# A scan stage in a hand-written order: clamp, delta and y a step sooner, copies of b over three steps, two diagonals together

## The chip, the cores and the metric

The kernel runs on one core of a Trainium2 chip. The metric is the device time of one execution in microseconds; the time of the kernel before is the median of three runs. One further execution was taken with the hardware profiler, and all rows below come from that one.

## The reference

A small language model tower over 2 x 2048 tokens: an embedding with running counts per skill, then a state-space block, then a routed feed-forward block, each on a layer norm of what stands before it. The stage at issue is the state-space scan. For each batch row (2) and direction (k = 0 forwards, k = 1 backwards), 128 channels with 16 states each are carried along 2048 positions:

```
delta = jax.nn.softplus(dts + dt_b[None, :, :, None])
def step(h, inp):
    dt, ut, bt, ct = inp
    h = jnp.exp(dt[..., None] * A) * h + (dt * ut)[..., None] * bt[:, :, None, :]
    y = jnp.einsum('bkdn,bkn->bkd', h, ct)
    return (h, y)
```

All of it is fp32. `dts`, `bt` and `ct` are linear in the block's input `u`.

## The kernel before

The stage is cut into 16 segments of 512 positions (NSEG = 16; s = 0 to 3 forwards and 4 to 7 backwards over the first batch row, 8 to 15 the same over the second), and each segment into 16 steps, one for each state n. Each engine runs its own queue strictly in the order in which the program writes it; the engines meet through semaphores alone. There is no planner: which step of which segment an instruction stands in is written out by hand, with `if n == ...`.

In one step n of segment s:

- ScalarE makes the decay exp(dl * A) of the next step, `decay` (L661), into one of two PSUM banks, so it can be one scan ahead.
- VectorE runs the recurrence over 512 positions, `scan` (L1034), on the decay and on the term (dt*u)*b, which lies in `hb` (the tile "big" of the rows).
- GpSimd multiplies two scanned states at a time with the C rows, `pair` (L511, 8 in a segment), and TensorE sums them over the states in one PSUM bank, `add_up` (L1363). The sums of pairs 6 and 7 of a segment are issued in steps 0 and 2 of the next.

Beside that, segment s prepares its followers:

- For s+1, TensorE makes the terms (dt*u)*b in four parts, `burst(s+1, i)` (L1342) at steps 0, 4, 9 and 13. A part fills four PSUM banks, and ScalarE copies these into `hb`, `copy_b(s+1, i, g)` (L645), at the steps that the table `copies` gives. A burst waits until all four copies of the one before it are done.
- For s+2, TensorE projects dt at step 1 (`dt`, L1247); VectorE clamps it (`clamped`, L954); ScalarE takes exp and ln (`softplus`, L598 and L600); VectorE forms delta (`delta`, L995); GpSimd multiplies delta with u (`gained`, L501, after pair 2); TensorE transposes this at step 11 (`du_t`, L1297); ScalarE copies it into `dut` (`copy_dut`, L635). Burst 3 writes the bank that this copy reads, so it waits for it.
- For s+2 also b: `diagonal` (L1010) builds three of four block diagonals on VectorE, the fourth is GpSimd's (L523). b comes from a transpose of saved rows (`turn_b`, then `save_b` on ScalarE), from a product (`b_t`, then `copy_bt`), or is brought back from SBUF (`bring_b`, L628). Where s+2 runs forwards, TensorE makes its C rows once delta is there (`c_rows`, L1258) and ScalarE copies them out (`copy_c`, L607).
- y of segment s-1 is taken out of its bank by ScalarE (`take_y`, L668), and only then may TensorE begin the sum of segment s there (`begin_y`, L1353 or L1355, at step 5).

The change touches the table `copies` (L80), the `softplus` helper and the step loop of ScalarE (L595, L720 on), and the step loop of VectorE (L1066 on).

Of the kernel before, what the change touches and what calls it, by code (L numbers as in the profile page):

```python
# [30 lines left out]
CQ = L // HC  # L31
# [34 lines left out]
def segment(s):  # L66

    b, r = divmod(s, K * CQ)
    k = r // CQ
    return b, k, b * CQ + (r if k == 0 else K * CQ - 1 - r)  # L70
# [12 lines left out]
def copies(s):  # L83

    if s == 0:
        at = {(0, 2): (0, 0, 0, 0), (0, 3): (2, 2, 2, 2), (1, 0): (4, 4, 5, 5), (1, 1): (7, 7, 8, 8),
              (1, 2): (10, 10, 11, 11), (1, 3): (14, 14, 15, 15)}
    elif s + 1 < NSEG:
        at = {(s + 1, 0): (1, 1, 2, 2)}
        at.update({(s + 1, i): (4 * i + 2, 4 * i + 2, 4 * i + 3, 4 * i + 3) for i in range(1, 4)})  # L90
    else:
        at = {}
    return [(n, t, i, g) for (t, i), steps in at.items() for g, n in enumerate(steps)]


def bass_lm_tower(nc, tok, tokrow, consts, constb, chan, tokm, projt, wint, convt, xbt, xct, xdt, dtw, alog, wout, wit,
# [13 lines left out]
    with ExitStack() as ctx:  # L110
# [432 lines left out]
        def _(act):  # L543
# [48 lines left out]
            act.preload_act_table_set("natural_log_exp_and_others")  # L592


            def softplus(s):  # L595

                act.wait_ge(x_min, s + 1)
                act.activation(xe[:], xe[:], ACT.Exp).then_inc(x_exp, 1)  # L598
                act.wait_ge(x_exp, s + 1)
                act.activation(xe[:], xe[:], ACT.Ln, bias=1.0).then_inc(x_ln, 1)  # L600

# [62 lines left out]
            def take_y(s):  # L664

                _, k, q = segment(s)
                act.wait_ge(sum_done, N * (s + 1))
                act.activation(ysv[:, q % CQ, :] if k == 0 else u[:, tokens(s)], ps[:, YB, :], ACT.Copy  # L668
                               ).then_inc(y_taken, 1)
# [36 lines left out]
                        act.wait_ge(q_w, q + 1)  # L706
                        act.activation(fa[:, q, :], ps[:, early_var[q], :], ACT.Relu, bias=chn("bi")).then_inc(q_f0, 1)

            softplus(0)
            copy_dut(0)  # L710
            softplus(1)
            act.wait_ge(neg_a, 1)
            act.wait_ge(eps_set, 1)
            for g in (0, 2):
# [6 lines left out]
            for s in range(NSEG):  # L721
                for n in range(N):
# [5 lines left out]
                        carry_on(s, 0)  # L728
                    if n == 1 and s == 0:
                        copy_dut(1)  # L730
                    if n == 4 and s > 0 and s % (2 * CQ) != CQ:
                        take_y(s - 1)
                    if n == (6 if s == 0 else 5) and s + 2 < NSEG:
                        softplus(s + 2)
                    if n == 10 and s + 2 < NSEG and segment(s + 2)[1] == 0:
                        copy_c(s + 2)
                    for step, t, i, g in copies(s):
                        if step == n:
                            copy_b(t, i, g)
                    if n == 9 and s + 2 < NSEG and brought(s + 2):  # L740
                        bring_b(s + 2)
                    if n == 12 and s + 2 < NSEG and by_rows(s + 2) and not brought(s + 2):
                        save_b(s + 2)
                    if n == 12 and 2 < s + 2 < NSEG and not by_rows(s + 2):
                        copy_bt(s + 2)
                    if n == 13 and s + 2 < NSEG:
                        copy_dut(s + 2)
                    if s == NSEG - 2 and n == 8:
                        act.wait_ge(bg_ready, 1)
# [61 lines left out]
        def _(dve):  # L811
# [254 lines left out]
            for s in range(NSEG):  # L1066
                for n in range(N):
                    scan(s, n)
                    if s == 0 and n < 4:
                        diagonal(1, n)  # L1070
                    if n == (5 if s == 0 else 3) and s + 2 < NSEG:
                        clamped(s + 2)
                    if n == (8 if s == 0 else 7) and s + 2 < NSEG:
                        delta(s + 2)
                    if s + 2 < NSEG and n == (11 if brought(s + 2) else 13):
                        diagonal(s + 2, 0)
                    if n > 13 and s + 2 < NSEG:
                        diagonal(s + 2, n - 13)
                    if s == NSEG - 1:
                        early(n)  # L1080

# [519 lines left out]
```

## Time and profile before

| | |
|---|---|
| median of 3 runs | 507.82 us (507.26 to 508.02) |
| profiled execution, its own time | 505.88 us |
| its span, first to last instruction | 504.20 us |
| TensorE matmul busy | 450.5 us, 89% |
| VectorE busy | 436.9 us, 87% |
| ScalarE busy | 388.4 us, 77% |
| GpSimd busy | 361.5 us, 72% |
| mean granted TensorE clock | 0.979 of full; 1.00 in every segment from 1 to 14 |

Engines stand as PE (TensorE; PEld its weight loads), DVE (VectorE), ACT (ScalarE), POOL (GpSimd) in the rows. An instruction's record runs a little into that of the next on the same engine, so the distance from start to start is the price in a full queue. A bracket at the end of a row gives the idle time of that engine just before it, and which instruction ended it. Segment 1 begins (scan 0) at 87.60 us, segment 14 at 392.76 us.

### The profile page before, as it was taken

How to read it: one execution, taken by the hardware profiler on the slowest of the kernel's cores; microseconds unless marked ns; L12 is line 12 of the kernel's file. 1: busy time of each engine (PE TensorE's matmuls, PEld its weight loads, DVE VectorE, ACT ScalarE, POOL GpSimd, SP SyncE). 2: the span in 40 equal slices, each digit the busy share in tenths (PEclk: the TensorE clock that was granted, in tenths of full speed). 3: DMA queues.
4: the chain of work that ended last, by engine and by line, in shares of the span. 5: the costliest groups of instructions: out<-in, count | busy, mean ns of one | idle time of the engine just before them, and what ended most of it. 6: DMA issues, size and time to landing. Idle time of an engine off the chain costs nothing.

```text
span 504.2 us, 7003 instructions
## 1 busy us (share of the span) xinstructions
PE 450.5 (89%) x2300; PEld 222.4 (44%) x2300; DVE 436.9 (87%) x503; ACT 388.4 (77%) x712; POOL 361.5 (72%) x197
## 2 busy tenths in 40 slices
PE   4693689999989899999999999989899898999996
PEld 3542344344434444444434344434344343366655
DVE  7997687989999999989898989999999989847555
ACT  3474688889898888888898989898888887855530
POOL 0353266888989899888888888989899987744200
PEclk9996779999999999999999999999999999999999
DMA  8505624445536444545555545646444555354201
GB/s 267 164 1 177 255 90 166 173 166 174 198 142 244 146 188 167 209 172 174 208 198 199 194 187 194 225 161 241 156 178 166 204 214 209 116 173 133 73 12 42
DMA packets 24146, 85.16 MB, mean 169 GB/s; under 512 B 3629, under 2 KB 13998, under 8 KB 15662
## 3 DMA queue, kind: packets, MB, share of 16 engines
q1 hardware_dynamic: 22082, 81.31, 45.1%
q0 software_dynamic: 1152, 3.15, 2.2%
q10 hardware_dynamic: 876, 0.26, 0.3%
q8 instruction: 18, 0.29, 0.2%
q14 instruction: 18, 0.15, 0.1%
HBM read 80.90 MB, written 3.80 MB: 168 GB/s over the span
## 4 chain that ended last, share of the span: by engine, by line
PE 55%; DVE 17%; POOL 10%; ACT 10%; issue 6%; DMA 1%; SPq 0%; POOLq 0%; DVEq 0%; ACTq 0%
PE ps L1363 28%; PE ps L1342 10%; POOL big L511 8%; DVE big L1034 7%; PE ps L1440 5%; ACT big L645 4%; ACT ps L661 4%; POOL du L501 2%; DVE xe L954 2%; DVE big L843 2%; PE ps L1258 2%; PE ps L1297 2%; PE ps L1449 1%; PE ps L1381 1%; PE ps L1372 1%
## 5 line engine op out<-in xcount | busy, mean ns | idle before, releaser
L511 POOL TENSOR_TENSOR big<-big 128x1024 f32<-128x1024 f32 x128 | 300.6, 2362 | 42.3 <-DVE big L1034 39.7
L1363 PE MATMUL ps<-big,cf 128*128 128x512 f32 x512 | 240.4, 604 | 10.9 <-POOL big L511 10.9
L1034 DVE TENSOR_TENSOR_SCAN big<-ps,carry,big 128x512 f32<-128x512 f32 x192 | 236.7, 1269 | 15.5 <-ACT ps L661 14.3
L661 ACT ACTIVATE ps<-dl,na 128x512 f32<-128x512 f32 x256 | 176.7, 698 | 25.7 <-DVE big L1034 24.5
L645 ACT ACTIVATE big<-ps 128x512 f32<-128x512 f32 x252 | 135.9, 596 | 22.1 <-PE ps L1342 22.0
L1363 PEld LDWEIGHTS ps<-big,cf 128*128 128x128 f32 x512 | 91.9, 190 | 126.0 <-issue 94.6
L1342 PE MATMUL ps<-bd,dut 32*128 32x256 f32 x1024 | 76.2, 412 | 9.0 <-issue 3.5
L1034 DVE TENSOR_TENSOR_SCAN big<-ps,big 128x512 f32<-128x512 f32 x64 | 75.7, 1212 | 9.6 <-ACT ps L661 9.1
L1342 PEld LDWEIGHTS ps<-bd,dut 32*128 32x128 f32 x1024 | 48.4, 190 | 58.2 <-issue 31.8
L501 POOL TENSOR_TENSOR du<-dl,u 128x512 f32<-128x512 f32 x15 | 19.1, 1271 | 25.4 <-DVE dl L995 25.4
L1010 DVE TENSOR_TENSOR bd<-ps,cf 128x512 f32<-128x512 f32 x50 | 33.1, 666 | 1.8 <-PE ps L1342 1.8
L1088 DVE TENSOR_TENSOR big<-ps,bg 128x512 f32<-128x512 f32 x16 | 11.0, 686 | 17.3 <-PE ps L1440 17.3
L391 POOL DMA_DIRECT2D big<-wsum x24 | 13.2, 552 | 15.9 <-issue 15.9
L1440 PEld LDWEIGHTS ps<-big 128*128 128x128 f32 x192 | 22.1, 192 | 3.6 <-issue 3.6
L1440 PE MATMUL ps<-big 128*128 128x64 f32 x192 | 22.7, 275 | 0.0
L1247 PE MATMUL ps<-u,wdt 128*128 128x512 f32 x32 | 18.9, 675 | 0.2 <-ACT u L588 0.2
L1297 PE MATMUL ps<-cf,du 128*128 128x128 f32 x64 | 10.5, 288 | 6.6 <-DVE du L1058 6.6
L494 POOL TENSOR_TENSOR big<-big,si 128x512 f32<-128x512 f32 x8 | 11.0, 1412 | 6.8 <-issue 6.8
L403 POOL CAST big<-f 128x384 bf16<-128x384 f32 x1 | 1.4, 1353 | 19.2 <-DVE f L902 19.2
L523 POOL TENSOR_TENSOR bd<-bts,cf 128x512 f32<-128x512 f32 x14 | 14.9, 1063 | 0.0
L635 ACT ACTIVATE dut<-ps 128x512 f32<-128x512 f32 x16 | 9.6, 601 | 5.8 <-PE ps L1297 5.8
L1353 PE MATMUL ps<-u,dcen 128*128 128x512 f32 x16 | 9.4, 674 | 3.9 <-ACT ysv L668 3.4
(188 smaller groups left out, 357.5 us busy)
## 6 DMA issues: line engine op xcount, KB each, us to landing
big<-crow SPq DMA_DIRECT2D x64, 1024.0 KB, 4.7
big<-wsum SPq DMA_DIRECT2D x24, 128.0 KB, 2.1
big<-wsum POOLq DMA_DIRECT2D x24, 128.0 KB, 2.4
big<-tokrow SPq DMA_DIRECT2D x2, 1024.0 KB, 6.7
big<-wr SPq DMA_DIRECT2D x1, 2048.0 KB, 11.7
wsum<-big SPq DMA_DIRECT2D x1, 2048.0 KB, 7.6
wes<-wsum SPq DMA_DIRECT2D x16, 128.0 KB, 4.2
h_t<-z SPq DMA_DIRECT2D x8, 128.0 KB, 2.2
```

What stands on the lines that cost most here:

```text
L501: pool.tensor_tensor(du[:, s % 2, :], dl[:, s % 3, :], u[:, tokens(s)], ALU.mult).then_inc(x_du, 1)
L511: pool.tensor_tensor(pv[:, at % NPV], hb[:, s % 2, 2 * j:2 * j + 2, :], cr[:, blk % NCR, n:n + 2, :], ALU.mult).then_inc(p_done, 1)
L523: pool.tensor_tensor(bd[:, TB - 1], by_32.unsqueeze(2).to_broadcast([128, N, PG]), con("id32").unsqueeze(1).to_broadcast([128, N, PG]), AL ...
L645: act.activation(b_room(t, i, g), b_bank(g), ACT.Copy).then_inc(b_copied, 1)
L661: act.activation(ps[:, AB + st % NA, :], dl[:, s % 3, :], ACT.Exp, scale=na[:, k * N + n:k * N + n + 1]).then_inc(a_ready, 1)
L1010: dve.tensor_tensor(bd[:, i], b_cols(s, i).unsqueeze(2).to_broadcast([128, N, PG]), con("id32").unsqueeze(1).to_broadcast([128, N, PG]), A ...
L1034: dve.tensor_tensor_scan(h, way(ps[:, AB + st % NA, :]), h, initial, ALU.mult, ALU.add).then_inc(scan_done, 1)
L1247: pe.matmul(ps[:, dt_bank[s], :], wdt[:, segment(s)[1], :], u[:, tokens(s)], start=True, stop=True).then_inc(x_ready, 1)
L1297: m = pe.transpose(ps[:, dut_bank[s], i * 128:(i + 1) * 128], du[:, s % 2, i * 128:(i + 1) * 128], con("ident"))
L1342: m = pe.matmul(ps[:, PB + g, k * NH * PG:(k + 1) * NH * PG], dut[rows, t % 2, blk, :], bd[rows, blk, ns].rearrange("p n t -> p (n t)"), s ...
L1363: pe.matmul(ps[:, YB, :], con("cen128"), pv[:, at % NPV, w, :], start=False, stop=stop).then_inc(sum_done, 1)
L1440: m = pe.matmul(ps[:, bank, g * TG:(g + 1) * TG], experts_of(q)[:, g, l, :], src[:, p, g * TG:(g + 1) * TG], start=True, stop=True)
```

## The change

Times of the steps are counted in n. In segments s >= 1:

| step | before | after |
|---|---|---|
| clamp of s+2, after scan | 3 | 2 |
| take_y of s-1 | 4 | 3 |
| exp / ln of s+2 | 5 / 5 | 4 / 5 |
| delta of s+2, after scan | 7 | 6 |
| copies of part 1 (four banks) | 6, 6, 7, 7 | 6, 6, 7, 8 |
| copy_c of s+2 | 10 | 9 |
| copies of part 2 | 10, 10, 11, 11 | 10, 11, 11, 12 |
| copy_dut of s+2 | 13 | 12 |
| diagonals 0, 1, 2 of s+2, after scan | 13 (11 where b is brought), 14, 15 | 13, 13, 15 |

Parts 0 and 3 are copied as before. Within step 12, `save_b` or `copy_bt` now stand ahead of the copy of b, and `copy_dut` after it. In segment 0 only the diagonals' steps change.

```
-        at = {(s + 1, 0): (1, 1, 2, 2)}
-        at.update({(s + 1, i): (4 * i + 2, 4 * i + 2, 4 * i + 3, 4 * i + 3) for i in range(1, 4)})
+        at = {(s + 1, 0): (1, 1, 2, 2), (s + 1, 1): (6, 6, 7, 8), (s + 1, 2): (10, 11, 11, 12),
+              (s + 1, 3): (14, 14, 15, 15)}
...
-                    if n == 4 and s > 0 and s % (2 * CQ) != CQ:
+                    if n == 3 and s > 0 and s % (2 * CQ) != CQ:
                         take_y(s - 1)
+                    if n == (6 if s == 0 else 4) and s + 2 < NSEG:
+                        softplus_exp(s + 2)
                     if n == (6 if s == 0 else 5) and s + 2 < NSEG:
-                        softplus(s + 2)
-                    if n == 10 and s + 2 < NSEG and segment(s + 2)[1] == 0:
-                        copy_c(s + 2)
-                    for step, t, i, g in copies(s):
-                        if step == n:
-                            copy_b(t, i, g)
+                        softplus_ln(s + 2)
                     if n == 9 and s + 2 < NSEG and brought(s + 2):
                         bring_b(s + 2)
+                    if n == (10 if s == 0 else 9) and s + 2 < NSEG and segment(s + 2)[1] == 0:
+                        copy_c(s + 2)
                     if n == 12 and s + 2 < NSEG and by_rows(s + 2) and not brought(s + 2):
                         save_b(s + 2)
                     if n == 12 and 2 < s + 2 < NSEG and not by_rows(s + 2):
                         copy_bt(s + 2)
-                    if n == 13 and s + 2 < NSEG:
+                    for step, t, i, g in copies(s):
+                        if step == n:
+                            copy_b(t, i, g)
+                    if n == (13 if s == 0 else 12) and s + 2 < NSEG:
                         copy_dut(s + 2)
...
-                    if n == (5 if s == 0 else 3) and s + 2 < NSEG:
+                    if n == (5 if s == 0 else 2) and s + 2 < NSEG:
                         clamped(s + 2)
-                    if n == (8 if s == 0 else 7) and s + 2 < NSEG:
+                    if n == (8 if s == 0 else 6) and s + 2 < NSEG:
                         delta(s + 2)
-                    if s + 2 < NSEG and n == (11 if brought(s + 2) else 13):
+                    if n == 13 and s + 2 < NSEG:
                         diagonal(s + 2, 0)
-                    if n > 13 and s + 2 < NSEG:
-                        diagonal(s + 2, n - 13)
+                        diagonal(s + 2, 1)
+                    if n == 15 and s + 2 < NSEG:
+                        diagonal(s + 2, 2)
```

## Rows read from the trace of the kernel before

**Rows 1.** The page, part 4: the chain that ended last, by engine.

```profile
PE 55%; DVE 17%; POOL 10%; ACT 10%; issue 6%; DMA 1%; SPq 0%; POOLq 0%; DVEq 0%; ACTq 0%
```

**Rows 2.** Windows, segments 1, 6 to 9: length, then each engine's busy time, instructions.

```profile
228.65:252.75 24.10, 22.97 (x111) 10.19 (x110) 22.45 (x23) 21.18 (x40) 20.96 (x11) 1.00 0.52 188
...
sum 120.61, PE 115.18 PEld 51.21 DVE 111.27 ACT 106.65 POOL 104.72; mean PE 23.04 PEld 10.24 DVE 22.25 ACT 21.33 POOL 20.94
```

**Rows 3.** The same for segments 2 to 5 and 10 to 13.

```profile
134.42:157.65 23.23, 21.40 (x105) 9.86 (x104) 22.23 (x23) 20.63 (x40) 20.95 (x11) 1.00 0.50 181
...
sum 184.55, PE 170.90 PEld 79.08 DVE 176.62 ACT 163.07 POOL 167.51; mean PE 21.36 PEld 9.89 DVE 22.08 ACT 20.38 POOL 20.94
```

**Rows 4.** Waits, 87.6 to 392.76: who for whom, total us, times, longest.

```profile
DVE big L1034 <- ACT ps L661: 16.3, 38, 1.1
POOL du L501 <- DVE dl L995: 11.1, 13, 0.9
```

**Rows 5.** Timeline of TensorE in segment 3: start, length, engine, line, operation, idle before.

```profile
135.84 1.15 PE L1342 MATMUL ps<-bd,dut 32*128 32x256 f32 x16
136.91 1.13 PE L1247 MATMUL ps<-u,wdt 128*128 128x512 f32 x2
137.88 1.88 PE L1363 MATMUL ps<-big,cf 128*128 128x512 f32 x4
...
150.09 1.98 PE L1363 MATMUL ps<-big,cf 128*128 128x512 f32 x4 [1.23 <-POOL big L511]
```

**Rows 6.** Timeline of VectorE in segment 3.

```profile
138.78 1.28 DVE L1034 TENSOR_TENSOR_SCAN big<-ps,carry,big 128x512 f32<-128x512 f32 x1 [0.74 <-ACT ps L661]
139.98 0.73 DVE L954 TENSOR_SCALAR xe<-ps,ch 128x512 f32<-128x512 f32 x1
140.63 3.62 DVE L1034 TENSOR_TENSOR_SCAN big<-ps,carry,big 128x512 f32<-128x512 f32 x3
...
145.65 0.72 DVE L995 SCALAR_TENSOR_TENSOR dl<-ps,ch,xe 128x512 f32<-128x512 f32 x1
...
155.29 0.67 DVE L1010 TENSOR_TENSOR bd<-ps,cf 128x512 f32<-128x512 f32 x1
```

**Rows 7.** Timeline of ScalarE in segment 3.

```profile
137.08 1.09 ACT L645 ACTIVATE big<-ps 128x512 f32<-128x512 f32 x2 [0.67 <-PE ps L1342]
138.05 0.69 ACT L661 ACTIVATE ps<-dl,na 128x512 f32<-128x512 f32 x1
138.67 1.08 ACT L645 ACTIVATE big<-ps 128x512 f32<-128x512 f32 x2
...
142.56 0.61 ACT L598 ACTIVATE xe<-xe 128x512 f32<-128x512 f32 x1
```

**Rows 8.** Timeline of GpSimd in segment 3.

```profile
146.46 1.27 POOL L501 TENSOR_TENSOR du<-dl,u 128x512 f32<-128x512 f32 x1 [0.85 <-DVE dl L995]
147.70 9.29 POOL L511 TENSOR_TENSOR big<-big 128x1024 f32<-128x1024 f32 x4
```

**Rows 9.** Timeline of TensorE in segment 7.

```profile
229.38 1.15 PE L1342 MATMUL ps<-bd,dut 32*128 32x256 f32 x16
...
235.06 1.12 PE L1355 MATMUL ps<-ysv,cf 128*128 128x512 f32 x2 [0.56 <-ACT u L668]
...
239.98 1.07 PE L1258 MATMUL ps<-u,xcb 128*64 128x512 f32 x2 [0.36 <-DVE dl L995]
...
246.25 0.66 PE L1297 MATMUL ps<-cf,du 128*128 128x128 f32 x4
...
248.78 1.15 PE L1342 MATMUL ps<-bd,dut 32*128 32x256 f32 x16 [0.16 <-issue]
```

**Rows 10.** Timeline of ScalarE in segment 7.

```profile
243.11 0.58 ACT L607 ACTIVATE cst<-ps 64x512 f32<-64x512 f32 x1
```

**Rows 11.** Timeline of VectorE in segment 7.

```profile
245.84 1.28 DVE L1034 TENSOR_TENSOR_SCAN big<-ps,carry,big 128x512 f32<-128x512 f32 x1 [1.04 <-ACT ps L661]
```

**Rows 12.** Timeline of TensorE in segment 15.

```profile
421.66 1.12 PE L1355 MATMUL ps<-ysv,cf 128*128 128x512 f32 x2 [1.01 <-ACT u L668]
```

More of the change, by code:

```diff
@@ L592, in _, with softplus_exp, softplus_ln @@
             act.preload_act_table_set("natural_log_exp_and_others")
-            def softplus(s):
+            def softplus_exp(s):
                 act.wait_ge(x_min, s + 1)
                 act.activation(xe[:], xe[:], ACT.Exp).then_inc(x_exp, 1)
+            def softplus_ln(s):
                 act.wait_ge(x_exp, s + 1)
@@ L707, in early @@
                         act.activation(fa[:, q, :], ps[:, early_var[q], :], ACT.Relu, bias=chn("bi")).then_inc(q_f0, 1)
-            softplus(0)
+            softplus_exp(0)
+            softplus_ln(0)
             copy_dut(0)
-            softplus(1)
+            softplus_exp(1)
+            softplus_ln(1)
             act.wait_ge(neg_a, 1)
```

## The prediction

> **What bounds the kernel now.** I read the page's chain of waits first, then the busy time by segment, then the waits, and then one segment on each engine in order of time. The chain [rows 1] is shared by all the engines: TensorE holds 55%, yet VectorE, GpSimd and ScalarE each hold 10 to 17%. So no engine is simply full; the segments run at the pace of a loop that passes through four in-order queues.
>
> I cut the scan stage at the starts of scan 0 of each segment. From segment 1 to segment 13, where the change works in full, there are two kinds. In five (s = 1, 6, 7, 8, 9; segment s+2 runs forwards, so C rows are made and copied) the total is 120.61 us, 24.12 each, TensorE busy 23.04, VectorE 22.25 [rows 2]. In the other eight (s = 2 to 5 and 10 to 13) it is 184.55 us, 23.07 each, with VectorE the fullest at 22.08 and TensorE at 21.36 [rows 3]. ScalarE and GpSimd have more room. So the first kind is 1.1 us above its fullest engine and the second 1.0 us: 120.61 - 115.18 + 184.55 - 176.62 = 13.4 us is all that reordering could give there.
>
> The waits say where that room is: VectorE waits 16.3 us for decays from ScalarE, and GpSimd 11.1 us, 13 times, for delta [rows 4].
>
> I follow segment 3 with T0 = 136.99, the end of the burst at step 0 [rows 5]. ScalarE copies two banks, makes decay(3), and scan 3 starts at T0+1.79 after 0.74 us idle [rows 6, 7]. Only after scan 3 comes the clamp (T0+2.99), so exp and ln come late (exp at T0+5.57), and delta starts at T0+8.66 [rows 6, 7]. GpSimd, done with pair 2 at T0+8.6, idles 0.85 for delta, multiplies du until 147.73, and then runs four pairs without a gap [rows 8]. TensorE idles 1.23 before the next sum, add_up 3 [rows 5]; that sum, the transposes of du, add_up 4, burst 3, two more sums and the next burst 0 follow one another up to T0+23.23, the segment's length [rows 3]. So in the second kind, delta's lateness sets the loop. In segment 7, of the first kind, TensorE's own queue sets it, with three holes: 0.56 until y was taken, 0.36 until delta, 0.16 at burst 3 behind the copy of dut [rows 9]; VectorE idles 1.04 at scan 11, because copy_c and two copies of b stand before that decay [rows 10, 11].
>
> **The change part by part.** Nothing is removed or added; every step keeps its instruction and its DMA queues are untouched. All the terms are waits.
>
> Clamp after scan 2. It needs dt, which ends at T0+1.05 [rows 5]. Its record is 0.73 [rows 6], some 0.65 before the next scan can start (139.98 to 140.63 in the same group), so scan 3 could start at T0+1.75 to 1.80; decay(3) holds it until T0+1.79 anyway. The clamp moves into a hole that is there already: 0.65 us of VectorE for nothing. If the hole shrinks because VectorE falls behind, the clamp costs 0.65 again, but then VectorE is the bound and has saved the hole.
>
> take_y, exp, ln. On ScalarE decay(4) ends at T0+3.3; take_y needs add_up 7 of the segment before, which ends at 139.76 = T0+2.77 [rows 5], so it does not wait and ends at T0+3.9. At 0.6 for take_y, exp and ln, as exp's record has it, decay(5) is there at T0+4.55, exp by T0+5.15, decay(6) at T0+5.84, ln by 6.4 [rows 7]; scans 4, 5, 6 start at T0+3.4, 4.6, 5.9 (some 1.18 us apart; [rows 6] give (3.62 - 1.28)/2 = 1.17). With take_y done at T0+3.9 TensorE's begin_y need not wait for its bank, since burst 1, ahead of it, ends no sooner (0.1 and 1.1 after add_up 7, so T0+3.9): its wait, 0.56 in segment 7, is gone [rows 9].
>
> Delta after scan 6 is then made from T0+7.1 to 7.8, 1.6 us sooner. GpSimd's du starts when pair 2 ends, T0+8.3, no more at T0+9.47: 1.2 us sooner, and with it pair 3, add_up 3, du's transposes, add_up 4, burst 3 and the next burst 0, since they follow without a gap. The loop would be 23.23 - 1.2 = 22.0. **Next late** is VectorE: its busy time in this segment is 22.23 [rows 3]. I add 0.3 for decays that still come 0.1 us late behind the copies (my walk has that at scans 5 and 13): 22.4 a segment.
>
> Copies of b over three steps. Two copies cost 0.97 us between decays (137.08 to 138.05) and a decay 0.62 (138.05 to 138.67), against a scan of 1.18 [rows 7]; so a step with two copies loses 0.4 and a step with one gains. In parts 1 and 2 the pattern becomes 2-1-1 and 1-2-1. With copy_c (0.58, [rows 10]) a step earlier, decay(11) follows copy_c alone. The 1.04 at scan 11 [rows 11] goes; about 0.25 comes back at scan 13, where g1, g2 stand before decay(13). Part 1's last copy ends at about T0+10.15, and burst 2 wants it at T0+10.25: cover of 0.1, where now it is 0.7. Without it each 0.1 us delays burst 2 and all behind it on TensorE by 0.1.
>
> copy_dut at step 12 is the one **new wait with something behind it**: ScalarE now stands before decay(14) until the transposes of du are done, and scan 14 waits for that decay. In segment 3 these follow add_up 3 (152.07) and take some 0.6 [rows 5, 9], so T0+15.7 today and 14.5 then; the copy is reached at T0+15.3, so no wait. In segment 7 they end today at 246.91 = T0+16.4 (its burst 0 ends at 230.53, [rows 9]); the holes of 0.36 and 0.56 taken off leave T0+15.5. In return burst 3 loses its 0.16.
>
> Two diagonals together after scan 13: a record of 0.67 each as before [rows 6], some 0.6 from start to start, scan 14 0.6 later and scan 15 not; GpSimd's pair 7 needs both scans, so nothing. They are also the cover for copy_dut: scan 14 is wanted at T0+17.2 instead of 16.0. The diagonal that stands after scan 11 where b is brought back is in nobody's way later: it is read in the next segment.
>
> The sum. First kind: TensorE without its holes, 24.10 - 0.56 - 0.36 - 0.16 = 23.02 in segment 7 [rows 2, 9], near its busy mean of 23.04; I take 23.15, so 120.61 - 5 x 23.15 = 4.9 us. Second kind: 184.55 - 8 x 22.4 = 5.3. In the last two segments only take_y and the copies move; begin_y of segment 15 waits 1.01 for take_y [rows 12], most of it met later by a wait for other work; 0.6 for both. Together 10.8 us. The profiled execution takes 505.88 (span 504.20 and 1.68 around it), so 495.1; the median of the runs is 507.82, 1.94 above, and carries over: **497.0 us**.
>
> **The rivals.** (a) ScalarE becomes the pace: it is busy 21.33 of 24.12 in the first kind [rows 2], and in order. If decays stay late by 0.4 to 0.5 per segment where I put 0.1 to 0.3, half the sum is left: 4 to 7 us, 501 to 504. For it: nearly every stall of VectorE is charged to a decay. Against: ScalarE still idles 0.67 for a burst in the very segment [rows 7].
>
> (b) The waits only change place: add_up still waits for GpSimd, since its pairs wait for scans too. Then 0 to 1 us: 507.8. Against: four pairs ran without a gap, so GpSimd was late through delta alone. The change's doing nothing where the clamp only waits for dt at the head of VectorE's queue ends here too.
>
> (c) **Slower**: copy_dut at the head of ScalarE. It decides from where the transposes end later than about T0+16.0 (scan 14 wanted at 17.2, less the copy and decay(14), 0.6 each); today they end at 16.4 in segment 7. If du does not come sooner, each segment pays 0.4 and more, and scan 14 with all of the next segment follows: 13 x 0.4 = 5 us, 513. The Trainium skill (TensorE: Matmul & The Clock Gate, Architectural detail: the array is 16× 32×32, not 1× 128×128) calls ScalarE's and VectorE's queues strict FIFO; by that rule decay(14) cannot pass, which is this rival. The trace agrees: before the copy at 137.08 ScalarE stood idle 0.67 with decay(3) behind it [rows 7]. Against it: x_delta is 1.6 us sooner by my walk.
>
> (d) More than the sum: both kinds come down to the busy times, 13.4 and 1 at the end: 493.4.
>
> **How the numbers follow.** The walk, 9 to 12.5 us saved (495.3 to 498.8): 0.62. (a) 0.19, (b) 0.07, (c) 0.06, (d) 0.06. Point: 497.0. The range leaves out (b), (c) and the ends of (a) and (d): 494.3 to 503.5. A measurement here can tell 0.2%, 1.0 us: faster 0.62 + 0.19 + 0.06 = 0.87, same 0.07, slower 0.06.
>
> **What would show it.** Right: scan 3's wait filled by the clamp, GpSimd's du straight after pair 2, begin_y and C rows on TensorE without a hole, VectorE's stall at scan 11 below 0.3, segments near 23.1 and 22.4. Wrong: a new wait of ScalarE for du's transposes, burst 2 waiting for the copy of part 1's fourth bank, or VectorE's wait for decays still above 10 us in segments 1 to 13.

## The result, and the profile after

The changed kernel takes 490.75 us, median of 6 runs (489.43 to 491.76), beside 507.91 for the kernel before (6 runs, 505.73 to 508.28): ratio 0.9671, interval 0.9648 to 0.9694. I had forecast 497.0 and 494.3 to 503.5; the time lies below that range. The profiled execution takes 489.43 (span 487.8), against 505.88 (span 504.20): 16.4 us gone from the span where my sum had 10.8.

The chain that ended last, by engine, in the kernel after (beside [rows 1]):

```profile
PE 58%; DVE 23%; ACT 8%; POOL 6%; issue 3%; DMA 1%; SPq 0%; POOLq 0%; DVEq 0%; ACTq 0%
```

TensorE and VectorE together went from 72% to 81%, GpSimd and ScalarE from 20% to 14%.

The windows of the kernel after, cut as in [rows 2] and [rows 3]. First segment 7 and the sum of segments 1, 6, 7, 8, 9, then segments 3 and 4 and the sum of segments 2 to 5 and 10 to 13. Columns: start and end, length, then busy time and instructions of PE, PEld, DVE, ACT, POOL, then granted clock and DMA.

```profile
221.29:244.12 22.83, 22.78 (x111) 10.15 (x110) 22.23 (x22) 20.93 (x40) 20.96 (x11) 1.00 0.52 198
...
sum 114.10, PE 113.90 PEld 50.77 DVE 110.32 ACT 104.72 POOL 104.77; mean PE 22.78 PEld 10.15 DVE 22.06 ACT 20.94 POOL 20.95
...
132.23:154.27 22.04, 21.52 (x106) 9.74 (x105) 22.04 (x22) 20.53 (x39) 20.90 (x11) 1.00 0.52 186
154.27:175.69 21.42, 20.89 (x110) 9.87 (x109) 21.16 (x23) 19.32 (x37) 20.94 (x11) 1.00 0.52 189
...
sum 176.57, PE 172.35 PEld 78.84 DVE 175.26 ACT 163.12 POOL 167.37; mean PE 21.54 PEld 9.85 DVE 21.91 ACT 20.39 POOL 20.92
```

Read length against busy time. With C rows TensorE is busy 22.78 of 22.82 on average; in the other kind VectorE is busy 21.91 of 22.07. The time went out of these segments: 120.61 - 114.10 = 6.5 us of the five, 184.55 - 176.57 = 8.0 us of the eight, and 1.9 us of what lies outside them (0.3 in segment 0, 1.5 in segment 14, 0.2 behind it).

Waits of VectorE from segment 1 to 13, kernel after (beside [rows 4]; total, times, longest):

```profile
DVE big L1041 <- ACT ps L664: 4.2, 15, 0.4
```

16.3 us in 38 waits became 4.2 us in 15. The row of GpSimd waiting for delta, 11.1 us, is no longer there.

Now segment 3, to be read with T0 = 133.08 + 1.15 = 134.23, the end of its burst 0. Timeline of VectorE, ScalarE, GpSimd and TensorE in the kernel after (start, length, engine, line, operation, idle before):

```profile
132.23 3.62 DVE L1041 TENSOR_TENSOR_SCAN big<-ps,carry,big 128x512 f32<-128x512 f32 x3
135.77 0.73 DVE L961 TENSOR_SCALAR xe<-ps,ch 128x512 f32<-128x512 f32 x1
136.41 4.83 DVE L1041 TENSOR_TENSOR_SCAN big<-ps,carry,big 128x512 f32<-128x512 f32 x4
141.16 0.73 DVE L1002 SCALAR_TENSOR_TENSOR dl<-ps,ch,xe 128x512 f32<-128x512 f32 x1
141.80 8.43 DVE L1041 TENSOR_TENSOR_SCAN big<-ps,carry,big 128x512 f32<-128x512 f32 x7
150.14 1.26 DVE L1017 TENSOR_TENSOR bd<-ps,cf 128x512 f32<-128x512 f32 x2
...
137.47 0.61 ACT L671 ACTIVATE ysv<-ps 128x512 f32<-128x512 f32 x1
138.56 0.65 ACT L598 ACTIVATE xe<-xe 128x512 f32<-128x512 f32 x1
139.08 0.71 ACT L664 ACTIVATE ps<-dl,na 128x512 f32<-128x512 f32 x1
...
149.30 0.60 ACT L638 ACTIVATE dut<-ps 128x512 f32<-128x512 f32 x1
...
142.56 1.27 POOL L501 TENSOR_TENSOR du<-dl,u 128x512 f32<-128x512 f32 x1
143.79 9.29 POOL L511 TENSOR_TENSOR big<-big 128x1024 f32<-128x1024 f32 x4
...
133.08 1.15 PE L1350 MATMUL ps<-bd,dut 32*128 32x256 f32 x16
146.19 1.98 PE L1371 MATMUL ps<-big,cf 128*128 128x512 f32 x4 [0.48 <-POOL big L511]
155.13 1.15 PE L1350 MATMUL ps<-bd,dut 32*128 32x256 f32 x16
```

None of the VectorE rows carries a bracket: no idle is left on it in this segment. The clamp stands after scan 2 in the place of the old 0.74 us hole [rows 6]; delta starts at T0+6.93, du at T0+8.33 without a wait, four pairs follow, and the copy of dut (T0+15.07) does not wait. Burst 0 to burst 0 is 22.05 us, where it was 23.23.

Segment 7, with C rows: TensorE, then VectorE, kernel after (beside [rows 9] and [rows 11]); the last line is VectorE's in the kernel before, where it stands right behind [rows 11]:

```profile
222.29 1.15 PE L1350 MATMUL ps<-bd,dut 32*128 32x256 f32 x16
227.35 1.12 PE L1363 MATMUL ps<-ysv,cf 128*128 128x512 f32 x2
231.84 1.07 PE L1266 MATMUL ps<-u,xcb 128*64 128x512 f32 x2
240.41 1.15 PE L1350 MATMUL ps<-bd,dut 32*128 32x256 f32 x16
245.12 1.15 PE L1350 MATMUL ps<-bd,dut 32*128 32x256 f32 x16
...
237.21 1.28 DVE L1041 TENSOR_TENSOR_SCAN big<-ps,carry,big 128x512 f32<-128x512 f32 x1 [0.23 <-ACT ps L664]
238.79 1.28 DVE L1041 TENSOR_TENSOR_SCAN big<-ps,carry,big 128x512 f32<-128x512 f32 x1 [0.30 <-ACT ps L664]
...
247.42 1.28 DVE L1034 TENSOR_TENSOR_SCAN big<-ps,carry,big 128x512 f32<-128x512 f32 x1 [0.30 <-ACT ps L661]
```

All three holes of TensorE are closed: no bracket before begin_y, before the C rows or before burst 3. VectorE's stall of 1.04 us is down to 0.23, at the same scan; counted from scan 0 of the segment it is scan 12, where my forecast says scan 11. The 0.30 at scan 13 behind it is not new: the kernel before has it too.

### The profile page after: what moved, and what is told of

Its sections match the earlier page's. It is cut to its first block, busy times and chain, and to the rows that moved or that the text cites. A ratio compares the mean times of both kernels' runs of the same rounds, so it can differ in the third digit from the quotient of the medians.

```text
span 487.8 us, 7003 instructions
## 1 busy us (share of the span) xinstructions
PE 450.0 (92%) x2300; PEld 221.3 (45%) x2300; DVE 434.7 (89%) x503; ACT 386.1 (79%) x712; POOL 361.4 (74%) x197
## 4 chain that ended last, share of the span: by engine, by line
PE 58%; DVE 23%; ACT 8%; POOL 6%; issue 3%; DMA 1%; SPq 0%; POOLq 0%; DVEq 0%; ACTq 0%
PE ps L1371 28%; DVE big L1041 12%; PE ps L1350 10%; POOL big L511 6%; PE ps L1448 6%; ACT big L648 5%; ACT ps L664 2%; DVE bd L1017 2%; DVE big L850 2%; PE ps L1266 2%; PE ps L1305 1%; PE ps L1457 1%; PE ps L1389 1%; DMA big<-tokrow 1%; PE ps L1380 1%
## 5 line engine op out<-in xcount | busy, mean ns | idle before, releaser
L1041 DVE TENSOR_TENSOR_SCAN big<-ps,carry,big 128x512 f32<-128x512 f32 x192 | 233.6, 1266 | 5.2 <-ACT ps L664 4.5
L648 ACT ACTIVATE big<-ps 128x512 f32<-128x512 f32 x252 | 139.2, 597 | 20.1 <-PE ps L1350 19.4
L1041 DVE TENSOR_TENSOR_SCAN big<-ps,big 128x512 f32<-128x512 f32 x64 | 74.6, 1208 | 5.8 <-ACT ps L664 5.0
L1017 DVE TENSOR_TENSOR bd<-ps,cf 128x512 f32<-128x512 f32 x50 | 32.1, 671 | 1.6 <-PE ps L1350 1.6
L391 POOL DMA_DIRECT2D big<-wsum x24 | 13.2, 551 | 15.9 <-issue 15.9
L1305 PEld LDWEIGHTS ps<-cf,du 128*128 128x128 f32 x64 | 7.7, 146 | 11.6 <-issue 10.9
```

Of the source, the lines that this page charges most:

```text
L648: act.activation(b_room(t, i, g), b_bank(g), ACT.Copy).then_inc(b_copied, 1)
L1017: dve.tensor_tensor(bd[:, i], b_cols(s, i).unsqueeze(2).to_broadcast([128, N, PG]), con("id32").unsqueeze(1).to_broadcast([128, N, PG]), A ...
L1041: dve.tensor_tensor_scan(h, way(ps[:, AB + st % NA, :]), h, initial, ALU.mult, ALU.add).then_inc(scan_done, 1)
L1305: m = pe.transpose(ps[:, dut_bank[s], i * 128:(i + 1) * 128], du[:, s % 2, i * 128:(i + 1) * 128], con("ident"))
```

## The experiments

Three questions were open: which part brings the time, why the parts bring more than my sum, and what holds the segments where they now stand. Segment 0 differs between executions of one kernel (last section), so parts are compared by the ratio to the kernel before and by the lengths of segments 1 to 14 in the profiled execution, cut at VectorE's scan 0.

| kernel | ratio (interval) | five with C rows | other eight | segment 14 |
|---|---|---|---|---|
| before | 1 | 120.61 | 184.55 | 21.69 |
| after | 0.9671 (0.9648 to 0.9694) | 114.10 | 176.57 | 20.21 |
| u_dt_chain | 0.9937 (0.9914 to 0.9960) | 119.54 | 184.25 | 20.80 |
| u_y | 0.9776 (0.9749 to 0.9803) | 117.73 | 177.16 | 20.60 |
| u_copies | 0.9743 (0.9716 to 0.9770) | 115.28 | 178.23 | 20.51 |
| u_late | 0.9722 (0.9679 to 0.9766) | 114.90 | 177.89 | 20.43 |
| u_diag | 0.9674 (0.9645 to 0.9704) | 114.12 | 176.85 | 20.39 |
| o_dt_chain | 0.9883 (0.9847 to 0.9918) | 119.62 | 179.21 | 21.65 |
| o_dt_y | 0.9760 (0.9717 to 0.9802) | 115.42 | 178.51 | 21.30 |
| o_copies | 0.9966 (0.9938 to 0.9994) | 119.55 | 184.17 | 21.34 |
| less_dve | 0.9663 (0.9622 to 0.9704) | 114.41 | 176.36 | 21.01 |
| less_pe | 0.9609 (0.9565 to 0.9653) | 112.39 | 176.47 | 20.22 |
| less_pe5 | 0.9615 (0.9572 to 0.9657) | 112.98 | 175.72 | 20.17 |
| less_dve_pe5 | 0.9613 (0.9572 to 0.9653) | 112.39 | 174.66 | 20.92 |

Labels with u_ are the kernel after with one part undone, those with o_ the kernel before with parts added, those with less_ the kernel after with work left out.

**One part undone.** u_dt_chain puts the clamp, exp and delta back:

```diff
-                    if n == (6 if s == 0 else 4) and s + 2 < NSEG:
+                    if n == (6 if s == 0 else 5) and s + 2 < NSEG:
                         softplus_exp(s + 2)
...
-                    if n == (5 if s == 0 else 2) and s + 2 < NSEG:
+                    if n == (5 if s == 0 else 3) and s + 2 < NSEG:
                         clamped(s + 2)
-                    if n == (8 if s == 0 else 6) and s + 2 < NSEG:
+                    if n == (8 if s == 0 else 7) and s + 2 < NSEG:
                         delta(s + 2)
```

> The changed kernel with the clamp back after scan 3, exp and ln both back in step 5, delta back after scan 7; copies of b, copy_c, copy_dut, y and diagonals as in the changed kernel. Theory A (delta's lateness set the segments without C rows, order of the copies those with): the idle time of GpSimd for delta and the stall at scan 3 come back, 0.8 to 1.1 us in each of eight segments and 0.2 to 0.5 in each of five, so 8 to 11 us slower than the changed kernel, about 500. Rival B (the copies and copy_c held the decays up, and the clamp chain only followed): at most 3 us slower, below 494.

Measured: 504.59 us. In ratio, (0.9937 - 0.9671) x 507.9 = 13.5 us of the 17 are lost. The old stalls of GpSimd (0.85, [rows 8]) and of VectorE (0.74, [rows 6]) are back (timeline of segment 3, GpSimd and VectorE, of this kernel):

```profile
148.44 1.27 POOL L501 TENSOR_TENSOR du<-dl,u 128x512 f32<-128x512 f32 x1 [0.85 <-DVE dl L1002]
...
140.77 1.28 DVE L1041 TENSOR_TENSOR_SCAN big<-ps,carry,big 128x512 f32<-128x512 f32 x1 [0.75 <-ACT ps L664]
```

So most of the gain needs delta's earlier start: 13.5 us, where I had expected 8 to 11.

u_y takes y out at step 4 again:

```diff
-                    if n == 3 and s > 0 and s % (2 * CQ) != CQ:
+                    if n == 4 and s > 0 and s % (2 * CQ) != CQ:
                         take_y(s - 1)
```

> The changed kernel with take_y back in step 4, now beside exp. Theory A: TensorE's hole before begin_y comes back, which counts only where TensorE is the bound, 0.5 us in each of five segments with C rows and in segment 5, and ScalarE's step 4 holds decay, y and exp, 1.6 us against a scan of 1.2, another 0.1 to 0.3 in eleven segments: 3 to 6 us slower than the changed kernel. Rival (y is covered anyway): within 1 us.

Measured: 496.77 us, 5.3 us lost by the ratio, 3.6 of it in the five segments with C rows, as TensorE's hole before begin_y is back (timeline of TensorE in segment 7 of this kernel):

```profile
232.76 1.13 PE L1363 MATMUL ps<-ysv,cf 128*128 128x512 f32 x2 [0.64 <-ACT u L671]
```

u_copies puts the copies of parts 1 and 2 of b back, two and two:

```diff
-        at = {(s + 1, 0): (1, 1, 2, 2), (s + 1, 1): (6, 6, 7, 8), (s + 1, 2): (10, 11, 11, 12),
-              (s + 1, 3): (14, 14, 15, 15)}
+        at = {(s + 1, 0): (1, 1, 2, 2)}
+        at.update({(s + 1, i): (4 * i + 2, 4 * i + 2, 4 * i + 3, 4 * i + 3) for i in range(1, 4)})
```

> The changed kernel with the copies of parts 1 and 2 back two and two over two steps each (steps 6, 6, 7, 7 and 10, 10, 11, 11); all the rest as changed. Theory A: decays come late only where copy_c or copy_dut stands near, 0.3 to 0.6 us in each of the five segments with C rows and 0 to 0.2 in the others, so 2 to 4 us slower than the changed kernel. Rival B: 8 to 10 us slower. Rival C (spreading is idle detail): within 0.5 us.

Measured: 495.05 us, 3.7 us lost by the ratio, inside what was expected.

u_late puts copy_c back to step 10 and copy_dut to step 13:

```diff
-                    if n == (10 if s == 0 else 9) and s + 2 < NSEG and segment(s + 2)[1] == 0:
+                    if n == 10 and s + 2 < NSEG and segment(s + 2)[1] == 0:
                         copy_c(s + 2)
...
-                    if n == (13 if s == 0 else 12) and s + 2 < NSEG:
+                    if n == 13 and s + 2 < NSEG:
                         copy_dut(s + 2)
```

> The changed kernel with copy_c back in step 10 (ahead of that step's one copy) and copy_dut back in step 13. Theory: the hole of TensorE at burst 3 comes back, 0.16 to 0.23 us, and the decay of scan 12 waits behind copy_c and a copy; the segments with C rows take 23.0 to 23.3, the others 22.0 to 22.3; 1 to 3 us slower than the changed kernel. Rival (copy_c and copy_dut are what the copies' spreading needs, so most of its gain goes): 4 us slower and more.

Measured: 492.97 us, 2.6 us lost by the ratio, whose interval overlaps that of the kernel after; segments 1 to 13 are longer by 0.80 + 1.32 = 2.1 us. u_diag puts the diagonals back to one after each scan:

```diff
-                    if n == 13 and s + 2 < NSEG:
+                    if s + 2 < NSEG and n == (11 if brought(s + 2) else 13):
                         diagonal(s + 2, 0)
-                        diagonal(s + 2, 1)
-                    if n == 15 and s + 2 < NSEG:
-                        diagonal(s + 2, 2)
+                    if n > 13 and s + 2 < NSEG:
+                        diagonal(s + 2, n - 13)
```

> The changed kernel with the diagonals back in their steps (after scan 11 or 13, then 14 and 15). Theory A: same instructions on VectorE, the decay of scan 14 waits behind the copy of du's transposes with 0.6 us less cover; where that decay is 0.2 to 0.6 late it costs that, so 0 to 5 us slower, and most where VectorE is the bound. Rival (the order of diagonals means nothing): within 0.5 us.

Measured: 491.38 us, nothing that can be told from the kernel after. Its 0.3 us in segments 1 to 13 rests on one profile and is left at that.

Undone singly, the parts cost 13.5 + 5.3 + 3.7 + 2.6 = 25 us: far more than the 17 that all of them bring together. They share what they remove.

**Parts alone.** o_dt_chain is the kernel before with the clamp after scan 2, exp at step 4, ln at step 5 and delta after scan 6, and nothing else:

```diff
+                    if n == (6 if s == 0 else 4) and s + 2 < NSEG:
+                        softplus_exp(s + 2)
                     if n == (6 if s == 0 else 5) and s + 2 < NSEG:
-                        softplus(s + 2)
+                        softplus_ln(s + 2)
...
-                    if n == (5 if s == 0 else 3) and s + 2 < NSEG:
+                    if n == (5 if s == 0 else 2) and s + 2 < NSEG:
                         clamped(s + 2)
-                    if n == (8 if s == 0 else 7) and s + 2 < NSEG:
+                    if n == (8 if s == 0 else 6) and s + 2 < NSEG:
                         delta(s + 2)
```

> The kernel before with only the clamp after scan 2, exp in step 4, ln in step 5 and delta after scan 6; copies, copy_c, copy_dut, y and diagonals as before. Theory A: the eight segments without C rows gain most of theirs, 0.6 to 0.9 us each, the five others 0.2 to 0.4: 6 to 9 us faster than before. Rival B (ScalarE's copies set the pace): at most 3 us faster.

Measured: 501.45 us, 5.9 us faster by the ratio, just under what was expected. The other eight gain 184.55 - 179.21 = 5.3 us, the five with C rows only 1.0. Why only 1.0, the timeline of segment 7 of this kernel tells (TensorE, then VectorE):

```profile
232.37 1.12 PE L1362 MATMUL ps<-ysv,cf 128*128 128x512 f32 x2 [0.90 <-ACT u L671]
...
236.86 1.07 PE L1265 MATMUL ps<-u,xcb 128*64 128x512 f32 x2
...
242.72 1.28 DVE L1041 TENSOR_TENSOR_SCAN big<-ps,carry,big 128x512 f32<-128x512 f32 x1 [1.34 <-ACT ps L664]
```

The hole before the C rows is gone, as I had it, but the one before begin_y grew from 0.56 to 0.90 and VectorE's stall from 1.04 to 1.34 [rows 9, 11]. One hole closed, another grew on the same queue.

o_dt_y is o_dt_chain with y taken out at step 3 as well:

```diff
-                    if n == 4 and s > 0 and s % (2 * CQ) != CQ:
+                    if n == 3 and s > 0 and s % (2 * CQ) != CQ:
                         take_y(s - 1)
```

> The kernel before with the clamp after scan 2, exp in step 4, ln in step 5, delta after scan 6, and take_y in step 3; copies of b, copy_c, copy_dut and diagonals as before. Theory (TensorE's holes add up in the segments with C rows, and the earlier clamp alone only moved the hole of the C rows to begin_y): of the holes 0.56, 0.36 and 0.16 only the last is left, so these five segments take 22.8 + 0.2 = 23.0 to 23.4 us each, 115 to 117 together against 119.6 without the y; the other eight 178 to 179; segments 1 to 13 together 293 to 296, 11 us faster than before. Rival (the copies in the way of decay(11) hold these segments): the five stay above 118.5.

Measured: 495.05 us, segments 115.42 and 178.51. TensorE in segment 7 of this kernel:

```profile
230.53 1.13 PE L1362 MATMUL ps<-ysv,cf 128*128 128x512 f32 x2
235.01 1.07 PE L1265 MATMUL ps<-u,xcb 128*64 128x512 f32 x2
243.82 1.15 PE L1349 MATMUL ps<-bd,dut 32*128 32x256 f32 x16 [0.17 <-issue]
```

Both holes are closed; only burst 3's 0.17 behind the late copy of dut is left, which the full change takes too. So delta's chain and y's step together bring 12.2 us of the 17 by the ratio; y's step brings 119.62 - 115.42 = 4.2 us in the five segments with C rows, once delta is early. It wasn't tried without delta.

o_copies is the kernel before with the copies over three steps, copy_c at step 9 and copy_dut at step 12, which stands behind step 12's copies of b as in the change:

```diff
-        at = {(s + 1, 0): (1, 1, 2, 2)}
-        at.update({(s + 1, i): (4 * i + 2, 4 * i + 2, 4 * i + 3, 4 * i + 3) for i in range(1, 4)})
+        at = {(s + 1, 0): (1, 1, 2, 2), (s + 1, 1): (6, 6, 7, 8), (s + 1, 2): (10, 11, 11, 12),
+              (s + 1, 3): (14, 14, 15, 15)}
...
-                    if n == 10 and s + 2 < NSEG and segment(s + 2)[1] == 0:
-                        copy_c(s + 2)
-                    for step, t, i, g in copies(s):
-                        if step == n:
-                            copy_b(t, i, g)
...
+                    if n == (10 if s == 0 else 9) and s + 2 < NSEG and segment(s + 2)[1] == 0:
+                        copy_c(s + 2)
...
-                    if n == 13 and s + 2 < NSEG:
+                    for step, t, i, g in copies(s):
+                        if step == n:
+                            copy_b(t, i, g)
+                    if n == (13 if s == 0 else 12) and s + 2 < NSEG:
                         copy_dut(s + 2)
```

> The kernel before with only the copies of parts 1 and 2 over three steps, copy_c in step 9, copy_dut in step 12 and the order inside step 12; clamp, exp, ln, delta, y and diagonals as before. Theory A: the segments without C rows stay at 23.2 us or lose up to 0.3 (copy_dut waits for du's transposes, which come no sooner), those with C rows gain 0.3 to 0.8: from 1 us slower to 4 us faster than before. Rival B: 8 us faster and more.

Measured: 505.16 us, 1.7 us faster by the ratio. The eight stay at 23.0 each; the five gain 1.1 us together, less than expected. The holes of 0.56 and 0.36 in TensorE's queue [rows 9] are both still there (over segments 1 to 13, 2.2 us in 4 waits and 1.6 in 5, as before), and with them the pace.

**What holds the segments now.** My forecast said that VectorE is late next. less_dve makes the first two diagonals of segments 2 to 15 for one of the 16 states, 1.0 us of VectorE's time in each segment:

```diff
-                dve.tensor_tensor(bd[:, i], b_cols(s, i).unsqueeze(2).to_broadcast([128, N, PG]),
...
+                w = N if s < 2 or i == 2 else 1
+                dve.tensor_tensor(bd[:, i, 0:w], b_cols(s, i)[:, 0:w].unsqueeze(2).to_broadcast([128, w, PG]),
...
```

> The changed kernel with the first two block diagonals of segments 2 to 15 built for one state of 16 only, so b of the other states is wrong there: some 1.0 us of VectorE's work per segment is left out and nothing else. Theory A (VectorE is the bound of segments 2, 3, 10, 11 and 13 after the change, TensorE of those with C rows and of segment 5, GpSimd of 4 and 12): the five fall by 0.6 to 1.0 us to GpSimd's 21 to 21.4, the others by less than 0.2: 2.5 to 5 us faster than the changed kernel. Rival (a loop through all queues still sets the pace): within 1 us.

Measured: 490.94 us, no change. Window of segment 3, then rows of its VectorE and TensorE, of this kernel:

```profile
134.75:156.80 22.05, 21.53 (x106) 9.73 (x105) 21.47 (x22) 20.31 (x39) 20.90 (x11) 1.00 0.53 191
...
153.46 0.26 DVE L1018 TENSOR_TENSOR bd<-ps,cf 128x32 f32<-128x32 f32 x2
...
149.50 1.98 PE L1372 MATMUL ps<-big,cf 128*128 128x512 f32 x4 [0.47 <-POOL big L511]
```

The two diagonals take 0.26 in place of 1.26, yet the segment is 22.05 long, against 22.04. "VectorE alone is the bound" falls.

The lengths need a second cut here. Between two scan 0s of VectorE, the other lengths of this kernel do move: segment 4 goes from 21.42 to 21.98, segment 5 from 22.72 to 22.24. Between two burst 0s of TensorE none of the 13 moves by more than 0.03 us. Where VectorE has room, its scan 0 slides against TensorE's queue, and the cut at scan 0 then takes time from one segment and gives it to its neighbour. So from here on I give both.

The next suspect was the loop of my walk (delta, du, pair 3, add_up, transposes, burst 3, two sums, burst 0), which I had put at 22.0. less_pe5 leaves out one of the two sums of pair 5, which stands near its end; less_dve_pe5 leaves out this and the diagonals' part:

```diff
                 pe.wait_ge(p_done, at + 1)
+                if j == 5:
+                    pe.matmul(ps[:, YB, :], con("cen128"), pv[:, at % NPV, 0, :], start=False, stop=False
+                              ).then_inc(sum_done, 2)
+                    return
                 for w in range(2):
```

> The changed kernel with one of the two sums of pair 5 left out in every segment, so y lacks one state: 0.9 us of TensorE's work, and this one lies in the loop (between burst 3 and the next burst 0). Theory D (in the segments without C rows VectorE and the loop through GpSimd and TensorE stand at the same 22.05 us, so neither alone moves the time): segments 2, 3, 10 and 11 stay within 0.1 us of 22.0 to 22.2; those with C rows, where TensorE is the bound, fall by 0.4 to 0.8. Rival (the loop alone is the bound there): segments 2, 3, 10, 11 fall to 21.3.

Measured: 488.22 us; segments 2, 3, 10 and 11 stay at 22.01 to 22.02 (by burst 0 at 22.34, 22.02, 22.34, 22.02), the five with C rows fall by 1.1 together (1.7 by burst 0), less than the expectation. In segment 3 VectorE is now busy for the whole length (window of this kernel):

```profile
136.19:158.20 22.01, 20.97 (x103) 9.26 (x103) 22.01 (x22) 20.53 (x39) 20.90 (x11) 1.00 0.52 187
```

> Both left out: the first two diagonals of segments 2 to 15 built for one state of 16 only (1.0 us of VectorE), and one of the two sums of pair 5 (0.9 us of TensorE, in the loop); b and y are wrong there. Theory D: only now do segments 2, 3, 10 and 11 fall, by 0.6 to 0.9 us, to 21.2 to 21.4, near GpSimd's 20.95; segments 1 to 13 together 6 to 9 us below the changed kernel's 290.7. Rival (GpSimd, or ScalarE's copies, was the bound at 22.05): they stay above 21.8.

Measured: 487.72 us. By scan 0, segments 2, 3, 10, 11 are 21.47, 21.98, 21.50, 21.97, as if two of the four had fallen by 0.7; by burst 0 they are 21.98, 22.00, 21.96, 21.98, and all four fall by 0.1 or less. Segments 1 to 13 lose 3.6 us, not the 6 to 9 expected, 2.5 of it by burst 0 in the five with C rows. Window of segment 3, then TensorE's burst 0 of segments 2, 3 and 4, its sum before the last of these, and GpSimd, of this kernel:

```profile
132.63:154.61 21.98, 20.93 (x103) 9.27 (x102) 21.43 (x23) 20.32 (x39) 20.96 (x11) 1.00 0.52 188
...
112.22 1.15 PE L1351 MATMUL ps<-bd,dut 32*128 32x256 f32 x16
134.20 1.15 PE L1351 MATMUL ps<-bd,dut 32*128 32x256 f32 x16
156.20 1.15 PE L1351 MATMUL ps<-bd,dut 32*128 32x256 f32 x16
...
154.28 1.98 PE L1376 MATMUL ps<-big,cf 128*128 128x512 f32 x4 [0.52 <-POOL big L511]
...
144.90 11.73 POOL L511 TENSOR_TENSOR big<-big 128x1024 f32<-128x1024 f32 x5
```

VectorE is busy 21.43 and TensorE 20.93 of 21.98, and TensorE waits for GpSimd's pairs, five of which run without a gap. So in those four segments VectorE's full queue (22.01 to 22.04), the loop over TensorE (22.05) and one over GpSimd (21.98) stand within 0.1 us of each other; taking one away shows the next. The first shows in less_pe5, where VectorE is never idle, and the second in less_dve, where VectorE has 0.6 us of room and the length stays; that the third is GpSimd's is read from this trace alone, as no kernel here gives GpSimd less to do.

less_pe does in pair 1 what less_pe5 does in pair 5 (`if j == 1:` in the same lines).

> The changed kernel with one of the two sums of pair 1 left out in every segment, so y lacks one state: 0.9 us of TensorE's work per segment is left out and nothing else. Theory A: the five segments with C rows and segment 5 fall by 0.4 to 0.8 us, to VectorE's 22.1 to 22.3, the others by less than 0.1: 2 to 4.5 us faster than the changed kernel. Rival (TensorE is no bound, its full look is the modelled ends): within 0.5 us.

Measured: 488.05 us. The five with C rows fall by 1.7 us (2.0 by burst 0). By scan 0 segment 8 even gains 0.07; by burst 0 all five fall, segments 1, 6 and 7 by 0.4, segment 8 by 0.55, segment 9 by 0.2. So TensorE's queue holds them, though they do not give back all that was taken out. Segment 5, which the expectation counted with them, does not fall (22.71, by burst 0 22.23), so another limit holds it.

**The risk of the copy of dut.** The third rival of my forecast was ScalarE standing at copy_dut with decay(14) behind it. dut_11 sets that copy one step sooner than the change does:

```diff
-                    if n == (13 if s == 0 else 12) and s + 2 < NSEG:
+                    if n == (13 if s == 0 else 11) and s + 2 < NSEG:
                         copy_dut(s + 2)
```

> The changed kernel with copy_dut one step sooner still, at the end of step 11: ScalarE then stands at the head of its queue until du's transposes are done, with decay(13) behind it. In segment 3 these end at 148.6 and decay(13) now starts at 148.2, in segment 7 at 238.8 against 238.1. Theory (the slower rival's mechanism, price by queue order): decay(13) comes 1.0 us later in segments without C rows, 1.2 in those with them, of which scan 13 shows 0.6 to 1.2: 5 to 13 us slower than the changed kernel. Rival (covered): within 1 us.

Measured: 502.15 us, ratio 0.9888 (0.9846 to 0.9930): 11.0 us slower than the change by the ratio; segments 1 to 13 are 301.88 in place of 290.67. Segment 3 of this kernel, ScalarE and VectorE:

```profile
154.91 0.60 ACT L638 ACTIVATE dut<-ps 128x512 f32<-128x512 f32 x1 [0.32 <-PE ps L1305]
...
156.12 1.28 DVE L1041 TENSOR_TENSOR_SCAN big<-ps,carry,big 128x512 f32<-128x512 f32 x1 [0.91 <-ACT ps L664]
```

The copy waits 0.32 for the transposes, the decay behind it is late, VectorE stands 0.91 at scan 13. That stall is there in all 13 segments, 0.91 to 1.74 us, 15.9 together, where the change has 1.6 at this scan; segments 1 to 13 lose 11.2. The mechanism is real; step 12 stands one step clear of it.

**A version to beat both.** Segment 0 keeps copy_c at step 10. better puts it at the end of segment 0's step 11:

```diff
-                    if n == (10 if s == 0 else 9) and s + 2 < NSEG and segment(s + 2)[1] == 0:
+                    if n == 9 and 0 < s < NSEG - 2 and segment(s + 2)[1] == 0:
                         copy_c(s + 2)
...
+                    if n == 11 and s == 0:
+                        copy_c(2)
```

> The changed kernel with copy_c of segment 0 at the end of step 11 instead of ahead of the copies of step 10. There ScalarE stands 1.77 us for the C rows, which TensorE makes behind a burst, with that burst's copies and decay(12) behind the wait, and scan 12 waits 2.27 us. Moved, the copies and decay(12) come 1.3 us sooner, burst 3 some 0.9: segment 0 shorter by 0.8 to 1.2 us, all others as they are; 490.75 less 1.0. Rival: the wait moves to the transposes that need the C rows, and nothing is gained.

Measured: 491.5 us, ratio 0.9684 (0.9648 to 0.9720), no gain: by scan 0, segment 0 is 0.6 shorter and segment 1 0.75 longer, and together they take 54.0 us as in the change (53.9). From burst 2 of segment 0, ahead of the edit's place, to burst 0 of segment 1 it is 11.7 us where the change has 12.0, so at most 0.3 of the 0.8 to 1.2 expected came. As the rival had it, TensorE now waits for that copy before the transposes of the C rows in segment 0 (timeline of this kernel):

```profile
81.41 0.43 PE L1331 MATMUL ps<-cf,cst 32*128 32x32 f32 x4 [0.28 <-ACT cst L610]
```

## Why the prediction was too small

**Right.** The mechanism, by its own marks but one. The clamp filled the hole before scan 3. du starts straight after pair 2. TensorE has no hole before begin_y, the C rows or burst 3. VectorE's stall behind copy_c, at scan 12 by right count, is 0.23, below 0.3. The mark that failed is that of the lengths, "near 23.1 and 22.4": they are 22.82 and 22.07. The walk of segment 3 had take_y at T0+3.3, delta at 7.1, du at 8.3, copy_dut at 15.3 and the loop at 22.0; the trace has 3.24, 6.93, 8.33, 15.07 and 22.05. The cover of 0.1 us at burst 2 held, with 0.25 (copied at 144.32, burst at 144.57). Rival (b), that waits only change place, is what each part alone did in part (o_dt_chain's 0.90); with all of them it did not happen. Rival (c) stayed at zero wait, and dut_11 shows its price. Rival (a) did not happen: 4.2 us of waiting for decays, under my mark of 10.

**Wrong: the sizes of three terms.** The steps that failed are the 23.15 taken for a segment with C rows, the 22.4 taken for each of the others, and the 0.6 for the last two. First, the segments with C rows, 4.9 forecast and 6.5 measured. I took the idle brackets as the holes' worth: 0.56 + 0.36 + 0.16 = 1.08. Measured from burst 0's start, begin_y, the C rows and burst 3 stood at 5.68, 10.60 and 19.40 [rows 9] and now at 5.06, 9.55 and 18.12: the holes were worth 0.62, 0.43 and 0.23, or 1.28. A record without a hole starts some 0.07 before the one ahead of it ends, so a bracket understates its hole by that. Five times 0.20 is 1.0 us; the other 0.65 is my 23.15 where the subtraction gave 23.02, an allowance that nothing needed.

Second, the other eight, 5.3 forecast and 8.0 measured. My walk gave the loop 22.0; I then set 22.4, as if VectorE were next late: its mean busy time of 22.08 and 0.3 for decays that still come late (beside it I had named segment 3's own 22.23, from which 22.4 does not follow). Measured are 22.07 on average, and the 0.33 too much, eight times, is the 2.6 us missed. In segments 2, 3, 10 and 11 no scan waits for a decay. I had walked 0.6 per ScalarE operation, the length of exp's record, where starts are closer (exp to decay(6): 139.08 - 138.56 = 0.52). By scan 0 the eight look unlike: 22.18, 22.04, 21.42, 22.72 and again 22.19, 22.06, 21.42, 22.54. By burst 0 they are 22.04, 22.05, 22.09, 22.24, 22.06, 22.04, 21.92 and 22.06, the 22.0 of the walk. Burst 0 of segments 5 and 6, to be read with that of segment 4 at 155.13:

```profile
177.22 1.15 PE L1350 MATMUL ps<-bd,dut 32*128 32x256 f32 x16
199.45 1.15 PE L1350 MATMUL ps<-bd,dut 32*128 32x256 f32 x16
```

Segments 4 and 12 begin a new direction and carry nothing in; their scans start 1.11 us apart in a full queue instead of 1.18, so VectorE gets ahead of TensorE there, and segments 5 and 13, cut at scan 0, look longer by part of it.

Third, the last two segments, 0.6 forecast and 1.65 measured: segment 14 gives 21.69 - 20.21 = 1.48, what follows 0.17. I never walked segment 14. VectorE's waits for decays there fell from 1.96 us in five stalls to 0.49 in two, as much as the segment got shorter. The longest stall in the kernel before, then all from the last stall on in the kernel after:

```profile
397.13 1.28 DVE L1034 TENSOR_TENSOR_SCAN big<-ps,carry,big 128x512 f32<-128x512 f32 x1 [0.75 <-ACT ps L661]
...
383.37 14.64 DVE L1041 TENSOR_TENSOR_SCAN big<-ps,carry,big 128x512 f32<-128x512 f32 x12 [0.30 <-ACT ps L664]
```

No single part brings it: o_dt_chain leaves the segment at 21.65, o_copies and o_dt_y take 0.3 to 0.4, and undoing any one costs 0.2 to 0.6. Another 0.3 us lies in segment 0, which differs by more than that between executions of one schedule (last section).

Together 6.5 + 8.0 + 1.9 = 16.4 us. Rival (d), at 493.4 and with a chance of 0.06, came nearest, but it and my 13.4 us "that reordering could give" had a wrong floor: segments 1 to 13 gave 14.5. I read TensorE's 115.18 of busy time as the least that five segments can take, and they take 114.10 with a busy time of 113.90. Busy time shrank by 1.3 us though no matmul was taken out. By my estimate the overlap of records accounts for 1.0 of it, five times the 0.20 above: a record behind a hole is counted whole, one in a full queue less the 0.07 that it shares with the record ahead. The remaining 0.7 us of the forecast's error lies between the executions: the profiled ones differ by 16.45, the medians by 17.16.

## What to carry to other kernels

Where four in-order queues feed one another, walk the segment in order of time on all of them, and walk every kind of segment, the last ones too: the walk was right to 0.3 us here, and what missed were the allowances laid on top and the segment that was not walked. Cut the segments at the engine that holds the pace: cut at another one, time seems to move between neighbours. Parts of such a change cannot be priced one at a time: undone singly they cost 25 us in sum where all together bring 17, and alone the chain of delta gave 6, the copies 2. Before taking the next engine for the bound, count how many limits stand at the same height; with three within 0.1 us, taking 1.0 us from one gave nothing.

## What the runs showed of the hardware

The granted clock of TensorE in the start phase differs between executions of the same work. From segment 1 to 14 it is 1.00, the upper of its two levels (2.4 GHz; the lower is 1.2); in a window of the start phase it is a mean over both. Windows of 55 to 65 and 65 to 75 us, kernel after (the last three figures are the granted clock, the DMA share and GB/s):

```profile
55.00:65.00 10.00, 5.28 (x50) 3.35 (x52) 8.29 (x10) 7.72 (x16) 4.09 (x3) 0.84 0.52 218
65.00:75.00 10.00, 10.00 (x46) 4.63 (x43) 7.81 (x8) 7.99 (x16) 7.41 (x4) 0.79 0.32 113
```

and u_copies, which has the same instructions up to the end of segment 0:

```profile
55.00:65.00 10.00, 7.61 (x46) 4.49 (x44) 6.36 (x9) 5.77 (x12) 2.99 (x2) 0.64 0.58 242
65.00:75.00 10.00, 8.12 (x36) 4.00 (x40) 8.52 (x10) 8.02 (x15) 5.86 (x4) 0.66 0.31 113
```

In the 15 us ahead TensorE was busy 6.15 in the one and 6.71 in the other, at 0.57 and 0.56. Segment 0 takes 31.1 us in the kernel after and 33.5 in u_copies. The six runs of the kernel after differ in the same way: three with a mean clock of 0.979 took 489.43 to 490.25 us, three with 0.969 took 491.26 to 491.76. That is more than u_diag's or better's edit could be worth, and why lengths of segments were compared, not spans.
